# Edge attention of a graph network: one register load per group of slots, and another order at the end of a lap

**Profile.** One profiled execution on the slowest core, in us unless ns is written; L12 is line 12 of the kernel. 1 busy time (PEld: TensorE's weight loads), 2 busy tenths in 40 slices (PEclk: granted clock), 3 DMA queues, 4 the chain that ended last, 5 costly groups with the idle time before them and its releaser, 6 DMA issues. The chain is left out here.

```text
span 2983.5 us, 53891 instructions
## 1 busy us (share of the span) xinstructions
PE 2124.8 (71%) x10266; PEld 1532.1 (51%) x10267; DVE 1782.0 (60%) x3813; ACT 1395.1 (47%) x3656; POOL 1638.8 (55%) x1740
## 2 busy tenths in 40 slices
PE   8847777777777777777699995555555555555555
PEld 5525555555555555555588884333333333333344
DVE  5547777777777777777599996333333333333347
ACT  2224555555555555555455553444444444444433
POOL 0036666666666666666011114777777777777730
PEclk9958999999999999999899997777777777777789
DMA  4437667676667676676111102333333333333321
GB/s 145 141 111 213 203 203 208 205 204 206 204 203 208 205 205 197 200 208 188 52 36 38 35 33 64 105 104 105 105 105 105 104 105 105 104 105 105 105 72 68
DMA packets 157139, 404.29 MB, mean 136 GB/s; under 512 B 37109, under 2 KB 59086, under 8 KB 157102
## 3 DMA queue, kind: packets, MB, share of 16 engines
q0 software_dynamic: 108800, 334.60, 38.4%
q1 hardware_dynamic: 48302, 69.25, 7.2%
HBM read 376.28 MB, written 27.42 MB: 135 GB/s over the span
## 5 line engine op out<-in xcount | busy, mean ns | idle before, releaser
L881 POOL DMA_INDIRECT kv<-kv_rows,stage x832 | 787.5, 946 | 451.5 <-issue 268.4
L1313 POOL DMA_INDIRECT r_buf<-x_rows,stage x832 | 787.5, 947 | 258.3 <-issue 222.1
L1383 PE MATMUL ps_mean<-r_buf,hot 128*128 128x256 f32 x1664 | 596.3, 521 | 464.6 <-DMA r_buf<-x_rows,stage 444.1
L1367 DVE TENSOR_TENSOR nodes<-nodes,ps_mean 128x256 f32 x832 | 350.4, 421 | 685.0 <-PE ps_mean L1383 637.6
L1383 PEld LDWEIGHTS ps_mean<-r_buf,hot 128*128 128x128 f32 x1664 | 409.4, 257 | 651.1 <-issue 360.0
L1209 PE MATMUL ps_sum<-kv,hot_m 128*128 128x265 f32 x1664 | 523.0, 408 | 0.0
L935 ACT ACTIVATE nodes<-ps_sum x832 | 328.2, 394 | 415.3 <-PE ps_sum L1209 301.3
L1334 ACT ACTIVATE hot<-iota_f,neg_loc 128x128 f32<-128x128 f32 x832 | 265.5, 389 | 531.5 <-PE ps_mean L1383 531.5
L1166 PE MATMUL ps_sum<-zero_b 128*128 128x265 bf16 x836 | 237.0, 284 | 236.6 <-ACT nodes L935 97.4
L1000 DVE TENSOR_TENSOR kv<-kv,ps_q 128x512 f32<-128x512 f32 x416 | 274.5, 678 | 191.0 <-DMA kv<-kv_rows,stage 168.1
L1188 PE MATMUL ps_q<-nodes,hot_t 128*128 x2496 | 361.7, 282 | 34.6 <-issue 20.8
(11 more groups left out here) (191 smaller groups left out, 2325.1 us busy)
## 6 DMA issues: line engine op xcount, KB each, us to landing
loc_all<-loc_rows SPq DMA_DIRECT2D x52, 512.0 KB
kv<-kv_rows,stage POOLq DMA_INDIRECT x832, 3.6
r_buf<-x_rows,stage POOLq DMA_INDIRECT x832, 2.7
kv_rows<-kv_sb SPq DMA_DIRECT2D x10, 1280.0 KB, 5.7
cut_in<-cut_rows SPq DMA_DIRECT2D x416, 8.1 KB
xt<-in_xT SPq DMA_DIRECT2D x10, 640.0 KB, 6.9
x_all<-in_x SPq DMA_DIRECT2D x24, 256.0 KB, 2.6
x_rows<-x_all POOLq DMA_DIRECT2D x24, 256.0 KB, 2.5
```

Source lines behind the costliest of these rows:

```text
L881: pool.indirect_dma_start(out=kv[:, par, g, j, 0:2 * F], out_offset=None, in_=e.kv_rows[:, :], in_offset=bass.IndirectOffsetOnAxis(ap=e.st ...
L1313: pool.indirect_dma_start(out=r_buf[:, g, j, :], out_offset=None, in_=e.x1_rows[:, :], in_offset=bass.IndirectOffsetOnAxis(ap=e.stage[:, 0 ...
L1367: dve.tensor_tensor(dst, dst, ps_sum[:, g % 2, j, 0:F], ALU.add).then_inc(added, 1)
L1383: pe.matmul(ps_sum[:, g % 2, j, 0:F], hot[:, g % 2, j, :], r_buf[:, g, j, :], start=True, stop=True).then_inc(summed, 1)
```

**Old kernel.**

| what | value |
|---|---|
| time, median of 3 runs | 2982.16 us (2981.03 to 2983.1) |
| the profiled execution: its own time | 2985.85 us |
| span of its trace | 2983.5 us |
| PE busy over the span | 2124.8 us (71%) |
| DVE busy over the span | 1782.0 us (60%) |
| POOL busy over the span | 1638.8 us (55%) |
| gathers of k and v (L881 POOL), 832 | 787.5 us busy, 946 ns of one |
| idle of POOL before them, waits for sums on PE | 151.0 us in 68 waits |
| idle of POOL before one of them within a run of gathers | 0.30 us |
| from a gather's issue to its landing | 3.6 us |
| attention laps | 201 us to 1440 us of the span |

**Reference program.**

```python
q = (feat @ Wq).reshape(N, H, D)             # H, D = 8, 32
k = (feat_c @ Wk).reshape(N, H, D)
v = (feat_c @ Wv).reshape(N, H, D)
e = jnp.einsum('ehd,ehd->eh', k[edge_src], q[edge_dst]) / np.sqrt(H * D)
m = jax.ops.segment_max(e, edge_dst, num_segments=N)
p = jnp.exp(e - m[edge_dst])
z = jax.ops.segment_sum(p, edge_dst, num_segments=N)
a = p / z[edge_dst]
msg = v[edge_src] * a[:, :, None]
ft2 = jax.ops.segment_sum(msg, edge_dst, num_segments=N)
```

**Change tried.** The four tables of registers become two, laid out per group: `steer_pe` holds for group n the windows of group n+6, the own banks and the next banks of group n (12 numbers), `steer_act` the windows and the banks to move out (8 numbers). TensorE loads 12 registers once per group in place of three loads of 4, ScalarE 8 once in place of two loads of 4. VectorE's load of one register moves ahead of the weighing of the lap's first group. In the lap's last group VectorE weighs first and scores then, and TensorE's `turn_score`, `spread_ends` and `turn_hot` go to other places among the sums.

```diff
@@ build_tables
+            pool.wait_ge(tab_a, 3)
+            grouped = e.win_at[0:1, :].rearrange("p (n j) -> p n j", j=GS)
+            pool.tensor_copy(e.steer_pe[:, 0:SLOTS_TAB // GS - PICK_AHEAD, 0:GS], grouped[:, PICK_AHEAD:, :])
+            pool.tensor_copy(e.steer_act[:, :, 0:GS], grouped)
...
-            step(dve.tensor_scalar(e.own_bank[:], win, BANKS - 1, None, ALU.bitwise_and))
-            step(dve.tensor_scalar(e.next_bank[:], win_after[:], BANKS - 1, None, ALU.bitwise_and))
-            step(dve.tensor_scalar(e.past_bank[:], e.next_bank[:], BANKS // 2, None, ALU.bitwise_xor))
+            step(dve.tensor_scalar(e.steer_pe[:, :, GS:2 * GS], grouped, BANKS - 1, None, ALU.bitwise_and))
+            step(dve.tensor_scalar(e.steer_pe[:, :, 2 * GS:3 * GS], after, BANKS - 1, None, ALU.bitwise_and))
+            step(dve.tensor_scalar(e.steer_act[:, :, GS:2 * GS], e.steer_pe[:, :, 2 * GS:3 * GS], BANKS // 2, None,
+                                   ALU.bitwise_xor))
@@ edge_attention, ScalarE, move_out
                 if j == 0:
-                    act.reg_load(win_regs, e.win_at[0:1, bass.ds(n * GS, GS)])
-                    act.reg_load(bank_regs, e.past_bank[0:1, bass.ds(n * GS, GS)])
+                    act.reg_load(regs, steer_act[0:1, bass.ds(n * (2 * GS), 2 * GS)])
@@ VectorE, bring_down and turn
-                dve.reg_load(lap_reg, e.own_bank[0:1, bass.ds(lap * LAP, 1)])
...
+                dve.reg_load(lap_reg, steer_pe[0:1, bass.ds((2 * i + par) * (RING * 3 * GS) + GS, 1)])
                 weigh_group(i, par, 0)
                 bring_down(i, par)
                 for g in range(1, RING):
 
                     far = left > 1 or (left and g < last)
+                    if g == last:
+                        weigh_group(i, par, g)
                     if left:
                         score_group(*nxt, g)
-                    if g == last:
-                        weigh_group(i, par, g)
@@ TensorE
+            def steer(i, par, g):
+
+                n = group_no(i, par, g)
+                pe.reg_load(regs + own_regs + next_regs, steer_pe[0:1, bass.ds(n * (3 * GS), 3 * GS)])
@@ pick_half
-                    pe.reg_load(regs, e.win_at[0:1, bass.ds(n * GS, GS)])
@@ sum_half
-                    pe.reg_load(own_regs, e.own_bank[0:1, bass.ds(n * GS, GS)])
-                    pe.reg_load(next_regs, e.next_bank[0:1, bass.ds(n * GS, GS)])
@@ turn
                 for g in range(RING - 1):
                     after = RING * (left + 1) - 1 - g
-                    if g > 0 and after >= 6:
-                        pick_half(*ahead(i, par, g, 6), 0)
-                        pick_half(*ahead(i, par, g, 6), 1)
+                    if g > 0:
+                        steer(i, par, g)
+                    if g > 0 and after >= PICK_AHEAD:
+                        pick_half(*ahead(i, par, g, PICK_AHEAD), 0)
+                        pick_half(*ahead(i, par, g, PICK_AHEAD), 1)
                     sum_half(i, par, g, 0)
                     turn_hot(*ahead(i, par, g, 1))
                     sum_half(i, par, g, 1)
                 last = RING - 1
+                steer(i, par, last)
+                if left > 1:
+                    pick_half(*ahead(i, par, last, PICK_AHEAD), 0)
+                sum_half(i, par, last, 0)
                 if left:
                     turn_score(*nxt)
-                if left > 1:
-                    pick_half(*ahead(i, par, last, 6), 0)
-                sum_half(i, par, last, 0)
+                    turn_hot(*ahead(i, par, last, 1))
+                sum_half(i, par, last, 1)
                 if left:
                     spread_ends(*nxt)
-                    turn_hot(*ahead(i, par, last, 1))
-                sum_half(i, par, last, 1)
                 if left > 1:
-                    pick_half(*ahead(i, par, last, 6), 1)
+                    pick_half(*ahead(i, par, last, PICK_AHEAD), 1)
                 if left:
                     turn_m(*nxt)
+                    steer(*nxt, 0)
                     drop_nodes(*nxt)
```

More of the change, by code:

```diff
@@ L50 @@
 BANK = 512
+PICK_AHEAD = 6
 assert NW >= AW and BANKS == 4
@@ L119, in build @@
             e.zero_b = e.sb("zero_b", [P, AW], BF16, life)
-            e.own_bank = e.sb("own_bank", [1, SLOTS_TAB], I32, life)
-            e.next_bank = e.sb("next_bank", [1, SLOTS_TAB], I32, life)
-            e.past_bank = e.sb("past_bank", [1, SLOTS_TAB], I32, life)
+            e.steer_pe = e.sb("steer_pe", [1, SLOTS_TAB // GS, 3 * GS], I32, life)
+            e.steer_act = e.sb("steer_act", [1, SLOTS_TAB // GS, 2 * GS], I32, life)
             with ExitStack() as edge_life:
@@ L256, in _ @@
             step(dve.tensor_scalar(win_after[:], win, 1.0, None, ALU.add))
-            step(dve.tensor_scalar(e.own_bank[:], win, BANKS - 1, None, ALU.bitwise_and))
-            step(dve.tensor_scalar(e.next_bank[:], win_after[:], BANKS - 1, None, ALU.bitwise_and))
-            step(dve.tensor_scalar(e.past_bank[:], e.next_bank[:], BANKS // 2, None, ALU.bitwise_xor))
+            grouped = win.rearrange("p (n j) -> p n j", j=GS)
+            after = win_after[:].rearrange("p (n j) -> p n j", j=GS)
+            step(dve.tensor_scalar(e.steer_pe[:, :, GS:2 * GS], grouped, BANKS - 1, None, ALU.bitwise_and))
+            step(dve.tensor_scalar(e.steer_pe[:, :, 2 * GS:3 * GS], after, BANKS - 1, None, ALU.bitwise_and))
+            step(dve.tensor_scalar(e.steer_act[:, :, GS:2 * GS], e.steer_pe[:, :, 2 * GS:3 * GS], BANKS // 2, None,
+                                   ALU.bitwise_xor))
             dve.wait_ge(tab_pe, 5)
@@ L845, in edge_attention @@
         RESCALE_STEPS = 4
+        steer_pe = e.steer_pe[:].rearrange("p n k -> p (n k)")
+        steer_act = e.steer_act[:].rearrange("p n k -> p (n k)")
         loc_laps = e.loc_rows.rearrange("(l s) r -> l (s r)", s=LAP)
@@ L889, in _ @@
         def _(act):
-            win_regs = [act.alloc_register(f"past_win{j}") for j in range(GS)]
-            bank_regs = [act.alloc_register(f"past_bank{j}") for j in range(GS)]
+            regs = [act.alloc_register(f"past_win{j}") for j in range(GS)]
+            regs += [act.alloc_register(f"past_bank{j}") for j in range(GS)]
             def stage_lap(i, par):
@@ L928, in move_out @@
                 if j == 0:
-                    act.reg_load(win_regs, e.win_at[0:1, bass.ds(n * GS, GS)])
-                    act.reg_load(bank_regs, e.past_bank[0:1, bass.ds(n * GS, GS)])
-                win = act.snap(win_regs[j], min_val=0, max_val=WINS_PAD - 1)
-                bank = act.snap(bank_regs[j], min_val=0, max_val=BANKS - 1)
+                    act.reg_load(regs, steer_act[0:1, bass.ds(n * (2 * GS), 2 * GS)])
+                win = act.snap(regs[j], min_val=0, max_val=WINS_PAD - 1)
+                bank = act.snap(regs[GS + j], min_val=0, max_val=BANKS - 1)
                 wait(act, summed, GS * n + j)
@@ L1275, in _ @@
                     spread_ends(0, 0)
+                pe.reg_load(regs, e.win_at[0:1, n * GS:(n + 1) * GS])
                 for half in range(2):
                     pick_half(*ahead(0, 0, n, 0), half)
+            steer(0, 0, 0)
             turn_m(0, 0)
```

**Effect.** Run time went up by 2.3%.

The changed kernel takes 3049.56 us (median of 4 runs, 3045.99 to 3059.01) against 2982.63 us before: 1.0229 times the time, 95% interval 1.0203 to 1.0255. It is slower by 67 us, where 32 us of gain were forecast.

What follows compares the result with a forecast made beforehand. It took a loop through sums, gather, multiply and score turn to bound each lap; -0.8 + 0.9 - 0.9 gave -0.8 us at best, taken as -0.65, or -32 us over 50 laps: 2950 us, range 2922 to 2984.

Steps and rivals of the forecast that it cites:

- The loop through the gather: Attention laps: sums free a buffer, gather, multiply, score turn, maxima, exponentials, next sums close the lap of about 23.3 us.
- The score turn: TensorE, lap's last group: behind a pick needing the late multiply and half of group 4's sums, it comes 0.9 us later.
- the two shorter gaps upstream: TensorE's shortened idle times before a group's sums, ahead of the score turn: claimed unable to bring the turn sooner.
- The earlier first sums: TensorE before the lap's first sums, where it idles 1.76 us: 0.8 us of gain, all on the loop.
- the sum of -0.8, +0.9 and -0.9 us per lap: Per lap: first sums sooner, score turn later, candidates sooner after it; -0.8 us at best, taken as -0.65.
- The earlier spread: Spread of the ends no longer waits for sums, so VectorE's candidates begin about 0.9 us sooner after the score turn.
- a price per load: Register loads: cost counts per load, not per register, so 12 registers should take about 0.43 us, an estimate.
- the load before the node drop: TensorE's register load ahead of the node drop: claimed to hide behind VectorE's work; no separate size given.
- The limit that was forecast: Attention laps: 16 gathers need 20.0 us, so at most 3.3 us of a lap of about 23.3 us can go.
- The case that I named for the slower side: Turn waits for late gather in most laps, 2.4 us later: +0.7 us per lap, 3017 us; slower by over 0.2%: 0.16.

**Why the prediction was wrong.**

**The main cause.** The change joins two things, a gain and a larger loss. With the register loads joined alone the kernel took 2912.4 us, 2.5% less than before. With TensorE's new order on top it took 3049.56 us, so the order costs 137 us or 2.7 us in each of about 51 laps. With only the turn of the scores and the spread of the ends put back in their old places on TensorE, and VectorE in the new order, it took 2912.36 us: these two products are the whole loss.

**How they cost it.** Each lap of a trace was cut at three events: the start of its first sums (their first clearing product), the start of the turn of the scores (their transposition on TensorE), and the start of the candidates (VectorE's first step after the spread). The medians over the laps from 350 to 1330 us (us; each column has its own median, so a row need not add up exactly):

| kernel | first sums to turn | turn to candidates | candidates to next first sums | lap |
|---|---|---|---|---|
| before | 13.21 | 3.79 | 6.61 | 23.54 |
| changed | 15.50 | 2.89 | 6.18 | 24.54 |
| joined loads, old order | 12.61 | 3.05 | 6.02 | 21.79 |
| changed, the turn alone put back | 13.05 | 4.41 | 6.15 | 23.94 |
| changed, with 13 more products in TensorE's idle stretch that clear a bank already cleared | 14.98 | 2.86 | 6.17 | 24.21 |

Against the joined loads with the old order, the whole loss of the changed kernel lies in the first column. Before, the turn stood ahead of a pick of q rows and half of group 4's sums. Afterwards it stands behind them, and they take 2.2 us (1043.05 to 1045.28 in the lap shown after the change). VectorE cannot scan before the turn. Its waits for it in a stretch of 1000 us, in the changed kernel and with the joined loads alone:

```profile
DVE runs L1031 <- PE ps_lap L1232: 127.8, 41, 3.7
```

```profile
DVE runs L1031 <- PE ps_lap L1232: 42.7, 41, 1.3
```

The turn put back alone gives only 36 us, as the spread behind the last sums then holds the candidates 1.5 us per lap; spread and turn back together give all 137.

**The loop through the gather: in most laps not the path.** I took a lap to be closed by a loop in which sums free a buffer, rows are gathered into it, VectorE multiplies them, and the turn of the scores follows. In the old order the turn does not stand behind that multiply at all. In the median lap it begins 1.33 us after the multiply's end before the change, 2.67 us after it in the changed kernel and 0.71 us with the joined loads alone. What comes last, as TensorE's rows in the laps read show, is its own row of products from the first sums to the turn: with the joined loads alone it idles there for 0.26, 0.34 and 0.18 us only. In the changed kernel the pick in front of the turn does need the multiply, but it starts right behind it (0.16 us) in 15 of 40 laps only. With the clearing products it does so in 4 of 41, and the turn is still late, 14.98 us.

**The score turn: mis-sized.** I took it as 0.9 us later than before, at 14.1 us from the first sums, by adding pick, gap and sums to the end of the multiply, which I left where it was. It came 2.3 us later, at 15.5. The turn of the kernel before was itself late, since four of the removed register loads stood on its path, and I wrote that the two shorter gaps upstream could not help. They help by 0.6 us where the turn keeps its place (13.21 to 12.61). Against that kernel the new order costs 2.9 us, of which 0.5 us goes again when the clock stays up (14.98).

**The earlier first sums: smaller than forecast.** I took 0.8 us of gain before the lap's first sums. From the turn of the maxima to the first sums it is 4.92 us before, 4.62 in the changed kernel and 4.33 with the joined loads alone: a gain of 0.3 and 0.6 us. So the sum of -0.8, +0.9 and -0.9 us per lap came out as -0.3, +2.3 and -0.9, or 1.1 us more of the 1.26 us by which a lap grew from turn to turn.

**The earlier spread: credited to the wrong part.** The 0.9 us that I took for the candidates came true in the changed kernel (3.79 to 2.89 after the turn). But with the joined loads and the old order it is 3.05, without a wait in most laps. Two loads between the pick and the half sums had held the spread up, so the reordering bought almost nothing to set against its cost.

**The clock: missing from the sum.** The new order moved the sums ahead of the stretch in which VectorE works out the maxima, and TensorE idles 1.6 us there. Its granted clock fell in each of the 39 laps looked at, against 10 of 40 before, none of 44 with the joined loads alone and 3 of 40 with the clearing products. In the laps it is 0.90 on average against 0.98 before, and in the stretch from the start of the pick to the first sums it is 0.50, the 1.2 GHz level:

```profile
1026.50:1029.78 3.28, 2.82 (x13) 0.50 0.72 197
```

The row (stretch, length, PE busy, granted clock, DMA share, GB/s) covers the 12 pick products that took 2.80 us there and 1.74 us seven us later. The first group's sums behind them take 3.65 us in the median lap against 2.74 before. Thirteen clearing products added to the idle stretch brought the clock to 0.99 and the time to 3028.78 us: 21 us. The Trainium skill says under "TensorE: Matmul & The Clock Gate", "HAM oscillation", that waits between bursts of products can send TensorE back to half rate again and again, so that each burst starts cold; this trace agrees, once in every lap, though the idle times read here, 1.56 and 0.64 us, are shorter than the waits for data of about 3 to 5 us of which that section tells. The other 116 us are for the most part not the clock's: with the clearing products the first group's sums take 2.74 us, as with the joined loads alone, and the lap is still 2.4 us longer, all of it between the first sums and the turn. What the clearing products themselves cost is open. From the turn of the maxima to the first sums it is 4.61 us with them and 4.33 with the joined loads alone; if all of these 0.3 us per lap are their own cost, the clock's share is some 36 us, an estimate, and otherwise it lies between 21 and that.

**The register loads: the size of one was wrong, the gain was larger.** From 307 ns for 1 and 344 ns for 4 registers on VectorE I drew a price per load and expected 0.43 us for 12; it is 0.85 us, so three loads of about 332 ns became one of nearly the same length. The gain lies in where the load stands. Two loads between the pick and the sums cost 1.06 us of idle array in each group. The table of waits before the change puts part of these idle times down to ScalarE's moves of a bank, but in the lap read ScalarE's release came at 1043.87, the second load ended at 1044.24, and the sums began at 1044.61. One load ahead of the pick, while the sums before it still run, shows as 0.26 to 0.34 us. With the old order the joined loads take 0.6 us from the first part of a lap, 0.7 from the second and 0.6 from the third. Joining and moving were not run apart, and neither were the loads of TensorE, ScalarE and VectorE; which of them wins the 2.5% is not shown. The wrong price did bite in one place: the load before the node drop, which I thought hidden, holds VectorE 0.43 us per lap, and behind the drop the kernel took 3041.89 us. The Trainium skill gives about 200 ns per register under "Runtime: NRT & Kernel Launch", "Instruction fetch mechanics". The page speaks of loads from HBM; these come from SBUF, and the measured 65 ns for a further register decides here.

**The limit that was forecast is not reached.** By the estimate of the forecast the gathers need 20.0 us per lap; the best kernels here stand at 21.9 us from turn to turn.

**The range.** It ended at 2984 us. The case that I named for the slower side had the turn 2.4 us later and gave 3017 us, with a chance of 0.16. Its 2.4 us came true, 2.3 us measured. The reason that it gave, a turn that waits for the late gather in most laps, held in 15 of 40; and it set against the 2.4 us a gain of 0.8 us in the first sums that came as 0.3. With the clock in no term, 3017 was too low.

**What to carry to other kernels.**

In a software pipeline whose engines work in program order, place a short product that starts the next serial chain ahead of longer work that does not have to precede it, and ask of each product moved up what the array is left with while the chain runs: here 137 us hung on the places of two products. Name the engine whose own queue comes last before the chain, and not only the latest arrival from memory. Judge each part of a joint change against the kernel with the other parts in it, not against the kernel before; a wait that one part removes must not be credited to another. Put a register load where the array still has queued work, and not between two bursts.

**What the runs showed of the hardware that was not expected.**

- A register load from SBUF is nearly flat only for few registers: on VectorE 307 ns for 1 and 344 ns for 4; on TensorE 332 ns for 4 and 849 ns for 12; on ScalarE 308 ns for 4 and 548 ns for 8. From the shorter to the longer load each further register costs 65 and 60 ns on the last two, and 12 ns on VectorE.
- TensorE's granted clock fell to 0.50 at the start of a lap in the changed kernel, where the engine had idled 1.56 and 0.64 us around one short product. In the kernel with the joined loads and the old order, with idle times of at most 1.0 us in the lap read, it stayed at 1.00 over the whole stretch:

```profile
350.00:1350.00 1000.00, 861.65 (x5394) 1.00 0.74 216
```

- The order costs 155 us with the old loads (3143.24 against 2988.1 us) and 137 us with the joined ones. From the first sums to the turn it is 17.42 us with the old loads, as the idle time between pick and sums then stands ahead of the turn too; the granted clock is also lower there (0.86 to 0.88 against 0.90), and the two were not separated.
